# Reordered issue, moved element-wise work and a swapped branch in a four-layer sequence kernel

### What is the reference?

```python
x = L0_attn_x                                                   # (4, 1024, 256), float32
x = layernorm(x + gated_linear_attention(x))                    # layer 1
x = layernorm(x + expert_attention(x))                          # layer 2
x = layernorm(x + drift_gated_attention(x))                     # layer 3
x = layernorm(x + ternary_network(x))                           # layer 4
...
# layer 2: 8 heads, per head one of 8 value experts and one of 8 output experts
gates = sigmoid(x @ w_gate); gm = one_hot(argmax(gates)) * gates
values = einsum('bhne,ehdk,bnd->bhnk', gm, value_experts, x)
out = softmax(causal(q k^T * SCALE)) @ values
out = einsum('bhne,ehkd,bhnk->bhnd', gm, output_experts, out).sum(axis=1)
...
# layer 3: 16 heads of 16
gate = tanh(gelu(drift * g_w1 + g_b1) @ g_w2 + g_b2)            # drift from a small normed network
gated = softmax(causal(Q K^T * scale)) * gate[:, None, None, :]
return (gated @ V) @ Wo + bo
...
# layer 4: ternary weights with a scale for each output
h = silu(tlin(x, w1)) * tlin(x, w2); h = gelu(tlin(h, h1)); h = gelu(tlin(h, h2)); return tlin(h, w3)
```

### Which lines change?

In the second layer's first value stage ScalarE takes the gates' exp before the wait for the value experts and their first cast, and GpSimd sets `vx` without waiting for the gates. In the third layer's projections the copy of `select` and the square root come ahead of the first two splits for the first sequence too. In its attention stage one value product follows each maxima tile up to the eighth, and behind the later tiles of the opening two filler products each are issued once all values are read. The addition of the output bias moves from GpSimd in the attention stage to VectorE in the output stage, and so does the scaling of the next sequence, from GpSimd to VectorE, one tile behind each residual addition. In the fourth layer the two TensorE programs change places under the branch.

```diff
--- before.py
+++ after.py
@@ -145,8 +145,8 @@
     inverse_sd(Chain(dve, s.nx_chain), dve, m, m.rstd[:, :], m.moments[:, :, 1], m.sd[:, :])
 
 
-def fetch_scale(engine, m, s, t):
-    engine.tensor_scalar(m.nx[:, t, :], m.nx[:, t, :], m.moments[:, t, 0:1], m.rstd[:, t:t + 1],
+def fetch_scale(dve, m, s, t):
+    dve.tensor_scalar(m.nx[:, t, :], m.nx[:, t, :], m.moments[:, t, 0:1], m.rstd[:, t:t + 1],
                       ALU.subtract, ALU.mult).then_inc(s.nx_ready, 1)
 
 
@@ -769,9 +769,9 @@
                         if t:
                             x_hi(act, t - 1)
                     x_hi(act, NT - 1)
+                    gate_exp(act)
                     act.wait_ge(ld.ve_in, 32)
                     first_value_hi(act)
-                    gate_exp(act)
                 expert_hi(1)
                 expert_hi(2)
                 take_gates(0)
@@ -826,14 +826,11 @@
                     pool.memset(denp[:, :, :], 1.0)
                     pool.memset(worst[:, :], 0.0)
                     expert_lo(0)
-                    expert_lo(1)
-                    pool.wait_ge(s4.gm_ready, 1)
                     pool.memset(vx[:, :, :, DH0:2 * DH0], 1.0).then_inc(ld.ones, 1)
                     pool.wait_ge(ld.rest_in, 48)
                     pool.tensor_copy(sel[:, :, :].rearrange("p n (a k) -> p (n a) k", a=2),
                                      pick[:, :].unsqueeze(2).to_broadcast([P, H0 * NE, DH0])).then_inc(ld.sel, 1)
-                else:
-                    expert_lo(1)
+                expert_lo(1)
                 for n, (h, t) in enumerate(order):
                     if t == 1 and 1 <= h < H0 - 1:
                         expert_lo(h + 1)
@@ -1260,8 +1257,8 @@
 
 PROJ3 = ("transposed xT_ready x_copied qk_mm z_ready lo_ready stack_mm act_stacked dve_stacked h_mm chain var_ready sd_ready hn_ready gelu_ready drift_ready "
          "g_ready g_gelu gate_in gate_ready")
-ATTN3 = "bias_added v_mm v_read v_chain vx_ready max_mm max_read combined even_shifted odd_shifted score_mm exp_ready pv_mm o_read"
-OUT3 = "turned rden o_ready turned_back oT_ready out_mm y_ready ones total flag_ready"
+ATTN3 = "v_mm v_read v_chain vx_ready max_mm max_read combined even_shifted odd_shifted score_mm exp_ready pv_mm o_read"
+OUT3 = "bias_added turned rden o_ready turned_back oT_ready out_mm y_ready ones total flag_ready"
 
 
 def layer3(nc, ctx, held, m, I, src, dst, former):
@@ -1382,6 +1379,14 @@
 
             @block.scalar
             def _(act):
+                entry_copy(act, m, s, xT)
+
+                if b == 0:
+                    act.wait_ge(ld.proj_in, 64)
+                    act.wait_ge(ld.select_in, 32)
+                    act.copy(select[:, :, :, :, :].rearrange("p a b r n -> p (a b r n)"), given[:, :]).then_inc(ld.select, 1)
+                act.wait_ge(s.var_ready, NT)
+                act.activation(sd[:, :], mom[:, :, 1], ACT.Sqrt, bias=m.eps[:, 0:1]).then_inc(s.sd_ready, 1)
                 def split(i):
                     c, n, kind = items[i]
                     act.wait_ge(s.qk_mm, i + 1)
@@ -1392,19 +1397,8 @@
                                               bias=(bk if kind else bq)[:, c:c + 1])
                     last.then_inc(s.z_ready, 1)
 
-                entry_copy(act, m, s, xT)
-
-                if b == 0:
-                    act.wait_ge(ld.proj_in, 64)
-                    for i in range(2):
-                        split(i)
-                    act.wait_ge(ld.select_in, 32)
-                    act.copy(select[:, :, :, :, :].rearrange("p a b r n -> p (a b r n)"), given[:, :]).then_inc(ld.select, 1)
-                act.wait_ge(s.var_ready, NT)
-                act.activation(sd[:, :], mom[:, :, 1], ACT.Sqrt, bias=m.eps[:, 0:1]).then_inc(s.sd_ready, 1)
-                if b:
-                    for i in range(2):
-                        split(i)
+                for i in range(2):
+                    split(i)
                 for i in range(len(items)):
                     if i + 2 < len(items):
                         split(i + 2)
@@ -1495,7 +1489,7 @@
         sb = lambda name, shape, dt=F32: own.enter_context(nc.sbuf_tensor(f"l3b_{name}_{b}", shape, dt))
         s = s2
         TPH = HALF // P
-        LAG, AHEAD, RB, CARRIES, RP, VALUES, BESIDE = 2, 4, 5, 8, 4, 3, 5
+        LAG, AHEAD, RB, CARRIES, RP, VALUES = 2, 4, 5, 8, 4, 3
 
         peak = sb("peak", [P, RP, 2, TPH], F32R)
         low, high = sb("low", [P, 2, 2, TPH]), sb("high", [P, 2, 2, TPH])
@@ -1627,13 +1621,17 @@
 
                 if b == 0:
                     pe.wait_ge(ld.value_in, 32)
-                for i in range(tiles_to[0]):
-                    for a in range(2):
-                        maxima(i, a)
-                    if i % 2 == 0 and i // 2 < BESIDE:
-                        value(i // 2)
-                for t in range(BESIDE, NT):
-                    value(t)
+                for i in range(max(tiles_to[0], NT)):
+                    if i < tiles_to[0]:
+                        for a in range(2):
+                            maxima(i, a)
+                    if i < NT:
+                        value(i)
+                    else:
+                        if i == NT:
+                            pe.wait_ge(s.v_read, NT)
+                        for a in range(2):
+                            warm(a, a)
                 pe.wait_ge(s.v_read, NT)
                 for i in range(len(steps)):
                     now = list(range(tiles_to[i], tiles_to[i + 1]))
@@ -1708,9 +1706,6 @@
                     step(pool.tensor_tensor(v[:, t % VALUES, :], v[:, t % VALUES, :], bv[:, :], ALU.add))
                     pool.tensor_scalar(vx[:, t, :, 0:DH1], v[:, t % VALUES, :].rearrange("p (h k) -> p h k", h=H1), gate[:, t:t + 1],
                                        None, ALU.mult).then_inc(s.vx_ready, 1)
-                if b == 0:
-                    pool.wait_ge(ld.out_in, 32)
-                pool.tensor_tensor(m.x[:, :, :], m.x[:, :, :], bo[:, :].unsqueeze(1).to_broadcast([P, NT, D]), ALU.add).then_inc(s.bias_added, 1)
                 if b == 0:
                     for stale in former.signals:
                         clear(pool, stale)
@@ -1767,6 +1762,7 @@
             def _(dve):
                 if b == 0:
                     dve.memset(m.ones[:, :], 1.0).then_inc(s.ones, 1)
+                dve.tensor_tensor(m.x[:, :, :], m.x[:, :, :], bo[:, :].unsqueeze(1).to_broadcast([P, NT, D]), ALU.add).then_inc(s.bias_added, 1)
                 for step in range(NT + 2):
                     if step < NT:
                         t = step
@@ -1780,6 +1776,7 @@
                                           rden[:, t % 2, :].unsqueeze(2).to_broadcast([P, H1, DH1]), ALU.mult).then_inc(s.o_ready, 1)
                     if step >= 2:
                         t = step - 2
+                        dve.wait_ge(s.bias_added, 1)
                         dve.wait_ge(s.out_mm, t + 1)
                         dve.tensor_tensor(y[:, t, :], bank(m.ps, 4 + t % 2, 0, D), m.x[:, t, :], ALU.add).then_inc(s.y_ready, 1)
                     if step == 1:
@@ -1787,13 +1784,12 @@
                         if b == 0:
                             dve.wait_ge(s.total, 1)
                             dve.tensor_copy(m.flag[:, :], bank(m.ps, 7, 0, 1, slice(0, 1))).then_inc(s.flag_ready, 1)
+                    if step >= 2:
+                        fetch_scale(dve, m, sf, step - 2)
 
             @block.gpsimd
             def _(pool):
                 clear(pool, s2)
-                pool.wait_ge(sf.nx_chain, 5)
-                for t in range(NT):
-                    fetch_scale(pool, m, sf, t)
 
             @block.sync
             def _(sp):
@@ -1946,10 +1942,10 @@
                                               c == 0 and part is uhi, c == HC - 1 and part is ulo)
                         last.then_inc(s.out_mm, 1)
 
-            with pe.If(misfit < 1):
+            with pe.If(misfit > 0):
+                run(lambda out, a, x, first, last: pe.matmul(out, a.bitcast(F32), x.bitcast(F32), start=first, stop=last))
+            with pe.Else():
                 run(lambda out, a, x, first, last: pe.matmul(out, a, x, start=first, stop=last))
-            with pe.Else():
-                run(lambda out, a, x, first, last: pe.matmul(out, a.bitcast(F32), x.bitcast(F32), start=first, stop=last))
 
         @block.scalar
         def _(act):
```

### Where does the old version spend its time?

The page is one execution under the profiler, slowest core; times in us unless marked ns, Lnnn a source line. Parts: engine busy times, 40 slices in busy tenths (PEclk is TensorE's granted clock), DMA queues, the critical chain, the costliest instruction groups (busy, mean ns, idle before and its releaser), DMA issues. The chain is left out here.

```text
span 3317.5 us, 49554 instructions
## 1 busy us (share of the span) xinstructions
PE 3158.2 (95%) x18066; PEld 2264.4 (68%) x18066; DVE 1831.4 (55%) x3090; ACT 1477.7 (45%) x2732; POOL 1018.0 (31%) x919
## 2 busy tenths in 40 slices
PE   7999999999999999999999999999999999999998
PEld 4667656975588756986578546555465588888886
DVE  4556745775467744866464665756557433333332
ACT  3332354424542254422543574655756644444443
POOL 1224424752266423753256304022040211111110
PEclk9999999999999999999999999998999999999999
DMA  6212111011121111111121001010100300000000
GB/s 204 67 39 72 33 31 56 31 47 39 30 71 39 39 28 47 39 52 34 32 61 52 2 3 51 2 27 1 9 20 2 131 25 13 13 13 14 7 7 14
DMA packets 182673, 124.07 MB, mean 37 GB/s; under 512 B 125216, under 2 KB 163360, under 8 KB 178976
## 3 DMA queue, kind: packets, MB, share of 16 engines
q1 hardware_dynamic: 182432, 120.87, 12.9%
HBM read 103.37 MB, written 28.44 MB: 40 GB/s over the span
## 5 line engine op out<-in xcount | busy, mean ns | idle before, releaser
L1950 PE MATMUL sums<-l_uhi,l_h 128*128 128x512 f32 x1024 | 406.3, 397 | 0.0
L1678 ACT ACTIVATE l3b_prob<-sums 128x512 f32<-128x512 f32 (+3 forms) x768 | 333.2, 493 | 160.4 <-PE sums L1593 121.7
L1950 PE MATMUL sums<-l_ulo,l_h 128*128 128x512 f32 x1024 | 403.9, 394 | 0.0
L644 POOL TENSOR_TENSOR l_qrow<-l_vm,l_qst 128x512 fp32r<-128x512 f32 x256 | 355.6, 1406 | 146.2 <-ACT l_qst L638 145.3
L1032 DVE TENSOR_REDUCE l2b_mx<-sums 128x1 fp32r<-128x1024 f32 (+7 forms) x256 | 192.6, 758 | 255.7 <-PE sums L943 254.0
L968 PE MATMUL sums<-sb_nx,l_vx 128*128 128x512 f32 (+3 forms) x768 | 302.2, 503 | 2.1 <-ACT l_od L1008 2.1
L1588 PE MATMUL sums<-l_qst,l_kst 64*128 64x512 f32 (+3 forms) x768 | 278.2, 426 | 15.6 <-ACT l3b_prob L1678 6.3
L2037 DVE TENSOR_TENSOR l_ulo<-l_made,l_uhi 128x512 fp32r<-128x512 f32 x128 | 90.4, 706 | 362.6 <-ACT l_uhi L1969 362.6
L1001 ACT ACTIVATE sb_nx<-sums 128x512 f32<-128x512 f32 (+3 forms) x384 | 182.3, 493 | 220.7 <-PE sums L960 215.4
L638 ACT CAST l_qst<-l_vm 128x512 fp32r<-128x512 f32 x256 | 158.2, 620 | 237.7 <-DVE l_vm L631 138.6
L1571 PE MATMUL sums<-l_kst,l_qst 64*128 64x512 f32 (+3 forms) x768 | 242.2, 443 | 22.2 <-DVE l3b_low L1690 11.8
(11 more groups left out here) (274 smaller groups left out, 7826.4 us busy)
## 6 DMA issues: line engine op xcount, KB each, us to landing
l_ve<-ve SPq DMA_DIRECT2D x32, 512.0 KB, 4.0
l_oe<-oe SPq DMA_DIRECT2D x16, 1024.0 KB, 5.0
between<-sb_x SPq DMA_DIRECT2D x48, 256.0 KB, 2.1
l_vm<-weights_copy SPq DMA_DIRECT2D x32, 352.0 KB, 3.4
sb_nx<-between SPq DMA_DIRECT2D x9, 1024.0 KB, 5.7
weights_copy<-h SPq DMA_DIRECT2D x2, 4096.0 KB, 26.1
l_ve<-inverse SPq DMA_DIRECT2D x32, 256.0 KB, 3.6
l_qst<-l3b_peak SPq DMA_DIRECT2D x512, 0.5 KB, 2.0
```

Of the source, the lines that this page charges most:

```text
L644: pool.tensor_tensor(rlo[:, i % RT, :], routed[:, i % RT, :], rhi[:, i % RT, :].bitcast(F32), ALU.subtract).then_inc(s3.routed_lo, 1)
L1678: act.activation(prob[:, i % RB, j, a, 0:hi - lo], bank(m.ps, part % SCORE, 0, hi - lo), ACT.Exp, scale=SCALE1).then_inc(s.exp_ready, 1)
L1950: run(lambda out, a, x, first, last: pe.matmul(out, a, x, start=first, stop=last))
```

### How long did it take before?

| | |
|---|---|
| time, median of 3 runs | 3319.31 us (3319.22 to 3327.77) |
| profiled execution: its own time | 3319.22 us |
| profiled execution: span | 3317.5 us |
| granted TensorE clock, mean | 0.986 |
| PE busy | 3158.2 us (95%) |
| DVE busy | 1831.4 us (55%) |
| ACT busy | 1477.7 us (45%) |
| POOL busy | 1018.0 us (31%) |

### What was predicted before the run?

TensorE, which others wait for, or a chain through VectorE was taken to bound every part; 4.6 + 8.4 + 2 + 0.5 = 15.5 us gave 3334.8 us, forecast as 3334.5 us, range 3325 to 3341.

### Faster or slower?

Run time went up by 1.0%.

| | before | after |
|---|---|---|
| time, median | 3320.02 us | 3357.44 us (3354.67 to 3363.92) |
| ratio | | 1.0102, 95% interval 1.0087 to 1.0117 |
| profiled execution: its own time / span | 3319.22 / 3317.5 us | 3355.75 / 3353.6 us |
| granted TensorE clock, mean | 0.986 | 0.981 |
| time at the lower clock level (1.2 GHz) in the profiled execution | 96 us | 128 us |

A forecast was written before the change was run, and what follows sets the result against it.

The forecast's parts named there:

- The exchanged branch: Fourth layer's swapped branch: with the select copy and standard deviation and the GpSimd memset, about +0.5 us together.
- The bias addition: Third layer's output stage, four times: about 2.4 us on VectorE ahead of the first reciprocal, 1.4 us of it exposed.
- The scaling on VectorE: Third layer's output stage, four times: eight operations of 0.35 us mostly fit VectorE's idle time; 0.7 us exposed.
- The exp ahead of the first cast: Second layer, once: the cast waits for the exp, value products start near 285.2, +4.6 us, nothing given back.
- The early memset: GpSimd memset: with the select copy and standard deviation and the swapped branch, about +0.5 us together.
- The select copy and the square root first: Ahead of the first two splits: with the GpSimd memset and the swapped branch, about +0.5 us together.
- The attention opening: Third layer's attention start, four times: last value read about 2.5 us earlier, about 3.6 us follows it; +0.5 us each.

### Why was the prediction wrong?

The direction was right, slower, and the size was not: 15.5 us were forecast and 37 us measured. The main cause is that TensorE, the busiest engine, got several new waits, and that its clock fell behind some of them. Between the two profiles, 36.1 us apart, TensorE idled 14.5 us more, and it spent 31 us more at the lower clock (1.2 GHz), which costs up to 16 us (an estimate, half of 31). Two kernels divide the loss. Bias addition on VectorE, exchanged arms and earlier exp, these three alone put into the kernel before, made it slower by 0.67% (0.53% to 0.81%, about 20 us). Everything else in the change, with these three put back, made it slower by 0.47% (0.31% to 0.64%, about 14 us), where about 5 us had been priced with the scaling's share. The terms one by one:

- **The exchanged branch, priced together with two others at 0.5 us.** This step failed most clearly. The exchange alone took 3329.55 us against 3322.5 us, ratio 1.0027 (1.0012 to 1.0041). The branch instruction lasted 0.09 us when it fell through into the arm that runs, and 6.88 us in the changed kernel, where that arm lies behind the whole other program. TensorE's first product in the fourth layer came 6.1 us later (7.1 us with the exchange alone). With the exchange kept but the unused arm cut to one product, the taken branch lasted 0.23 us and the kernel took 3319.30 us, so the distance is the cause. The trace has one 16384-byte packet of the instruction queue at 2665.6 us, in the midst of the branch's 2661.1 to 2668.0 us; no packet of that queue lies in the near branch's 0.23 us. The Trainium skill, "Runtime: NRT & Kernel Launch", Instruction fetch mechanics, says that prefetch is sequential and that a taken branch out of the prefetched pages must wait for the target page; by that rule, the trace agrees, with 6.88 us. The Trainium skill, "Advanced Engine Details and Errata", Control Flow Timing, gives about 108 ns for a compare and branch; 0.09 us is near it, and the far taken branch, 6.88 us, is not. In the kernel before, a jump over the unused arm stood at the end; it lasted 3.36 us and ended 13.5 us ahead of the kernel's end, under VectorE's tail, so the exchange removed nothing that counted. That jump goes over a whole arm too, but the DMA queues were quiet (2% busy, against about 90% during the branch, while weights and tokens are loaded), and its instruction packet started 1.0 us in and not 4.5 us in. So some of the 6.88 us is probably the busy queues; no kernel separates the two.

- **The bias addition, priced at 1.4 us of exposed start in each of four stages.** The wait was right: with bias, branch and exp moved and the clock up, a stage grew by 1.3 to 1.6 us. What the step left out is the clock. TensorE idled 1.65 us there in the first stage and 1.9 us in the others. In 7 of the 12 stages of three kernels with this addition, 3.4 or 6.8 us at 1.2 GHz followed, and the mean granted clock of the stage was 0.76 to 0.88 instead of 1.00: in all four stages of the changed kernel, in three of four with the bias alone moved, and in none with bias, branch and exp moved. In the changed kernel the stages grew by 3.0, 4.6, 3.3 and 3.3 us, 14.3 us together, where 8.4 us had been forecast with the scaling.

- **The scaling on VectorE, priced at 0.7 us a stage.** Too dear: alone it gave a ratio of 0.9997 (0.9985 to 1.0008), and 0.17 us a stage. The 0.40 us operations fill idle time of VectorE, and the last one ends inside the change of stage.

- **The exp ahead of the first cast, priced at 4.6 us.** The mechanism held, and the size nearly: the first value product came 6.4 us later with this edit alone, and 6.6 us in the changed kernel, but 1.9 to 2.1 us of that are gate logits at the lower clock, about 7 us for 4.98 us. Four kernels that keep the old order had slow logits too, so that part is not the edit's; against kernels with equally slow logits the product came 5.2 us later. TensorE had no idle time in that stage to give anything back.

- **The early memset, priced at nothing.** Wrong. It was the cast behind it that mattered: GpSimd's 3.6 us cast of a 128x4096 tile no longer waits for the gates and runs beside the chain that makes them, and a VectorE operation of 0.43 us took 3.68 us. With bias, branch and exp put back, TensorE then starved for 2.82 us, and the stretch took 4.6 us more than in a kernel with equally slow logits and without the early cast. In the full change the same collision (3.97 us for 0.69 us) is hidden, because the later exp already makes TensorE's products start late: the stretch took 116.7 us with both edits, 116.8 us with the exp edit alone and 116.5 us with the early memset and cast but not the exp edit. The Trainium skill, "GPSIMD Engine Reference", Specifications, says that GpSimd shares its SBUF interfaces with VectorE, with contention for VectorE instructions with two SBUF inputs or in a 2-port mode. The trace agrees, with 3.97 us for a tensor-tensor operation that reads two tiles of SBUF; in the kernel before the same cast (3.61 us) ran beside VectorE operations that read PSUM, each at its usual 0.69 us.

- **The select copy and the square root first, priced at nothing.** Wrong by some 2 us. The first two splits now stand behind the square root, which needs VectorE's moments; TensorE waits 5.00 us for the split, and the third projection starts 8.60 us after the first instead of 6.74 us. The stage as a whole still came out 1.4 us shorter in the profile, since it had 10 us less of the lower clock.

- **The attention opening, priced at 0.5 us.** Nearly right: the first score product starts 0.75 us later in each of the four stages, 3.0 us together. The last value was read 1.5 us earlier and not 2.5 us, as had been assumed.

What is left of the 36.1 us are 3.5 us in the second layer's later stages, with 10 us more at the lower clock than before, and 2.7 us in the fourth layer behind its first product. Whether the change brings them about or chance does is not settled, but chance suffices: two kernels changed in the fourth layer alone were 2.3 and 2.8 us longer in these stages of the second layer, and four kernels whose fourth layer is as before took up to 3.9 us more behind the first product. The unchanged kernel also varied from run to run, from 3313.48 to 3332.68 us. By ratio, the two kernels that divide the change make 1.0067 x 1.0047 = 1.0114, against 1.0102 measured; the intervals allow that, and the 5 us of the exp and the 5 us of the early cast, of which the full change pays one, point the same way.

### What carries over to other kernels?

Count a wait of the busiest engine twice: once for itself, and once for the clock that may fall behind it; here a wait of 1.6 us cost 1.6 us in some stages and 3.3 us in others. Let the arm that runs stand first under a branch, or keep what lies ahead of it short. Before a wait is taken away, ask whether it kept two engines apart: the wait for the gates looked idle on GpSimd and kept its 3.6 us cast out of VectorE's way. Before a difference between two profiles is put down to an edit, look at the same stretch in kernels that leave it alone: gate logits of 7 us for 5 us turned up in four of them.

### What did the runs show of the hardware that I had not expected?

- A taken branch over a long arm lasted 6.88, 7.87 and 7.81 us in three kernels while the DMA queues were 90% busy, the jump over the other arm at the end 3.36 to 4.32 us in five kernels with quiet queues, a taken branch over a single product 0.23 us, and one that fell through 0.09 us.
- A GpSimd cast of 3.6 us stretched VectorE operations from 0.43 to 3.68 us and from 0.69 to 3.97 us, until 0.3 to 0.6 us behind its own end; the same cast beside VectorE operations that read PSUM did not.
- After the same idle time of 1.9 us TensorE's granted clock fell in some stages and stayed at 1.00 in others.
